# Second cross attention: scores on 32-row bands of one stacked key tile per four heads, natural score matmuls between turned ones

### Which function is being tuned?

```python
def _L1_xattn_ref(x, y, Wq, bq, Wk, bk, Wv, bv, W1, b1, W2, b2):
    ...
    q = (x @ Wq + bq).reshape(B, N, NUM_HEADS, HEAD_DIM)   # (8, 256, 16, 8)
    k = (y @ Wk + bk).reshape(B, M, NUM_HEADS, HEAD_DIM)   # (8, 512, 16, 8)
    v = (y @ Wv + bv).reshape(B, M, NUM_HEADS, HEAD_DIM)
    scale = 1.0 / np.sqrt(HEAD_DIM)
    scores = jnp.einsum('bnhd,bmhd->bhnm', q, k) * scale
    attn = jax.nn.softmax(scores, axis=-1)
    out = jnp.einsum('bhnm,bmhd->bnhd', attn, v).reshape(B, N, IMAGE_DIM)
    h = jax.nn.relu(out @ W1 + b1)
    return h @ W2 + b2

x = x + _L1_xattn_ref(_layernorm(x), ctx_768, ...)
x = x + _L1_ffn_ref(_layernorm(x), ...)
```

### What was edited?

The sixteen key tiles of single heads (two tensors) become one tile of four blocks of 512 columns, one per group, which VectorE writes directly; ScalarE's sixteen copies that scaled the other heads' rows to zero are gone, with their semaphore. Natural and turned score matmuls read only the 32 rows of their head. The eight steps of a group take the heads in the order 0, 1, 2, 3, 0, 2, 1, 3. A natural head that was issued whole after two turned steps is now issued with them: its first 128 query rows between the two matmuls of the even step, its second between those of the odd step, always a head of other rows than the turned one. Its wait for the maximum two heads back stands ahead of the even step's first turned matmul.

```diff
--- before.py
+++ after.py
@@ -133,7 +133,7 @@
 
 
         KH = [first.sb(f"e_k_high{i}", M) for i in range(2)]
-        KS01 = first.sb("e_k_stacked01", 2 * JY * M, f32r)
+        KS = first.sb("e_k_stacked", GY * M, f32r)
         QA = [first.sb(f"e_q_with_max{i}", N, f32r) for i in range(2)]
         identr = first.sb("e_ident", P, f32r)
         ME = [first.sb(f"e_max{i}", NT * JY) for i in range(2)]
@@ -142,7 +142,6 @@
         NMX = [first.sb(f"e_negmax{i}", NT * P, f32r) for i in range(2)]
         PTE = [first.sb(f"e_probsT{i}", 2 * JY * N) for i in range(2)]
 
-        KW = PTE[0]
         bqs_e = first.sb("e_bq_selected", GY)
         US = [first.sb(f"e_outT{i}", N) for i in range(2)]
         RE = first.sb("e_recip", NT * JY)
@@ -185,9 +184,6 @@
         KXH, KXL = fifth.sb("b_kT_high", TK, f32r), fifth.sb("b_kT_low", TK, f32r)
         QXH, QXL = fifth.sb("b_qT_high", N, f32r), fifth.sb("b_qT_low", N, f32r)
         fifth.end()
-        fifth.begin()
-        KS23 = fifth.sb("e_k_stacked23", 2 * JY * M, f32r)
-        fifth.end()
         fifth.keep("fifth_shared")
         mk8, mkb = sb("b_mask", M, u8, parts=1), sb("b_mask_row", M, bf16, parts=1)
         onesrow = sb("a_ones_row", P, parts=1)
@@ -252,7 +248,7 @@
                  "b_s b_max b_exp b_pt b_ptc_dve b_ptc_act b_y "
                  "c_xf experts_r c_lg c_exp c_h c_sg c_h2 c_y c_yd f_xf f_exp f_h f_sg f_up f_h2 f_h2_pool f_y f_yd "
                  "d_xf d_bq d_q d_qc d_k d_kc d_v d_vc d_vo d_voc d_s d_max d_exp d_pt d_ptc_dve d_ptc_act d_y "
-                 "e_constants e_kprep e_k e_kh e_ks e_v e_vc e_xf e_q e_qh e_qs e_qs_late e_s e_max e_t e_qa e_st e_exp e_u e_uc "
+                 "e_constants e_kprep e_k e_kh e_v e_vc e_xf e_q e_qh e_qs e_qs_late e_s e_max e_t e_qa e_st e_exp e_u e_uc "
                  "e_ut e_on e_ot e_otc e_h e_hc e_y").split()
 
         names += "norm_var norm_rstd norm_negmean norm_act norm_xn norm_xt bias_xb experts_xh experts_xl c_done f_done".split()
@@ -280,10 +276,16 @@
         def nth(layers, layer):
             return layers.index(layer) + 1
 
-        def keys(k, a=0, b=M, rows=slice(0, P)):
-
-            k0 = k % (2 * JY) * M
-            return (KS01, KS23)[k // (2 * JY)][rows, k0 + a:k0 + b]
+        def head_rows(k):
+
+            return slice(k % JY * BY, (k % JY + 1) * BY)
+
+        def keys(k, a=0, b=M):
+
+            k0 = k // JY * M
+            return KS[head_rows(k), k0 + a:k0 + b]
+
+        HEAD_OF_STEP = (0, 1, 2, 3, 0, 2, 1, 3)
 
 
         FREE_FROM = 2 * JY * (GY - 2) + JY
@@ -863,20 +865,26 @@
                 mm(pb(4 + g, 0, N), col("ew", "wq", g * P, (g + 1) * P),
                    XF[:, :]).then_inc(S["e_q"], 1)
 
-            def e_scores(k):
+            def e_scores_free(k):
                 g, j = k // JY, k % JY
-
-                pe.wait_ge(S["e_ks"], k + 1)
                 if j == 0 and g < 2:
                     pe.wait_ge(S["e_qs"], g + 1)
                 if j == 0 and g >= 2:
                     pe.wait_ge(S["e_qs_late"], g - 1)
                 if k >= 2:
                     pe.wait_ge(S["e_max"], maxima_done(k - 2))
-                for i in range(NT):
-                    last = mm(PP[k % 2][:, i * M:(i + 1) * M], QS[:, g * N + i * P:g * N + (i + 1) * P],
-                              keys(k))
-                last.then_inc(S["e_s"], 1)
+
+            def e_scores_tile(k, i):
+                g = k // JY
+                last = mm(PP[k % 2][:, i * M:(i + 1) * M], QS[head_rows(k), g * N + i * P:g * N + (i + 1) * P],
+                          keys(k))
+                if i == NT - 1:
+                    last.then_inc(S["e_s"], 1)
+
+            def e_scores(k):
+                e_scores_free(k)
+                for i in range(NT):
+                    e_scores_tile(k, i)
 
             def e_maxima(g):
 
@@ -893,8 +901,9 @@
                               last=i == NT - 1)
                 last.then_inc(S["e_t"], 1)
 
-            def e_turned(g, n):
-                k, j = n // JY, n % JY
+            def e_turned(g, n, beside=None):
+
+                k, j = n // JY, HEAD_OF_STEP[n]
                 u = 2 * JY * g + n
                 if n == 0:
                     pe.wait_ge(S["e_qa"], g + 1)
@@ -904,9 +913,14 @@
                 last_use = max((w for w in range(u) if turned_bank(w) == turned_bank(u)), default=None)
                 if last_use is not None:
                     pe.wait_ge(S["e_exp"], last_use + 1)
+                if beside is not None and n % 2 == 0:
+                    e_scores_free(beside)
                 for q in range(2):
                     mt = 2 * k + q
-                    last = mm(pb(turned_bank(u), q * N, (q + 1) * N), keys(JY * g + j, mt * P, (mt + 1) * P), QA[g % 2][:, :])
+                    last = mm(pb(turned_bank(u), q * N, (q + 1) * N), keys(JY * g + j, mt * P, (mt + 1) * P),
+                              QA[g % 2][head_rows(j), :])
+                    if beside is not None and q == 0:
+                        e_scores_tile(beside, n % 2)
                 last.then_inc(S["e_st"], 1)
 
             def e_weigh(g, mt):
@@ -943,10 +957,8 @@
                 e_scores(k)
             for g in range(GY):
                 for n in range(2 * JY):
-                    e_turned(g, n)
                     k = ahead + JY * g + n // 2
-                    if n % 2 == 1 and k < HY:
-                        e_scores(k)
+                    e_turned(g, n, k if k < HY else None)
                     if n == 2 and g >= 1:
                         e_weigh(g - 1, 2)
                         e_weigh(g - 1, 3)
@@ -1152,9 +1164,6 @@
                     if L == "f":
                         A(UPS[slot][:, 0:N], pb(banks[slot][1], (n - 1) * N, n * N), ACT.Copy).then_inc(S["f_up"], 1)
                     A(SG[slot][:, 0:n * N], pb(banks[slot][0], 0, n * N), ACT.Silu).then_inc(S[f"{L}_sg"], 1)
-                    if L == "c" and q < 2 * (GY - 1):
-                        for k in (2 * q, 2 * q + 1):
-                            e_head_keys(k)
 
             def e_high_keys(g):
                 act.wait_ge(S["e_k"], g + 1)
@@ -1162,11 +1171,6 @@
 
                     act.wait_ge(S["e_kprep"], g)
                 A(KH[g % 2][:, :].bitcast(f32r), pb(KEY_BANKS[g]), ACT.Copy).then_inc(S["e_kh"], 1)
-
-            def e_head_keys(k):
-                g, j = k // JY, k % JY
-                act.wait_ge(S["e_kprep"], g + 2)
-                A(keys(k), KW[:, g * M:(g + 1) * M], ACT.Copy, scale=col("ew", "heads", j, j + 1)).then_inc(S["e_ks"], 1)
 
             e_high_keys(0)
             experts("c", C_INNER)
@@ -1210,8 +1214,6 @@
                 if g >= 2:
                     last = A(QT0[:, cs], q, ACT.Identity, bias=col("ew", "bq", g, g + 1))
                 last.then_inc(S["e_qh"], 1)
-            for k in range(JY * (GY - 1), HY):
-                e_head_keys(k)
 
             def e_with_maxima(g):
                 act.wait_ge(S["e_t"], g + 1)
@@ -1470,7 +1472,7 @@
             def e_whole_keys(g):
 
                 dve.wait_ge(S["e_kh"], g + 1)
-                V.scalar_tensor_tensor(out=KW[:, g * M:(g + 1) * M], in0=KH[g % 2][:, :], scalar=col("ew", "selk"),
+                V.scalar_tensor_tensor(out=KS[:, g * M:(g + 1) * M], in0=KH[g % 2][:, :], scalar=col("ew", "selk"),
                                        in1=pb(KEY_BANKS[g]), op0=ALU.mult, op1=ALU.add).then_inc(S["e_kprep"], 1)
```

### Where does the old version spend its time?

One profiled execution on the slowest core, in us unless ns is written; L12 is line 12 of the kernel. 1 busy time (PEld: TensorE's weight loads), 2 busy tenths in 40 slices (PEclk: granted clock), 3 DMA queues, 4 the chain that ended last, 5 costly groups with the idle time before them and its releaser, 6 DMA issues.

```text
span 178.5 us, 3363 instructions; the slowest of 8 cores (176.2 to 178.5 us)
## 1 busy us (share of the span) xinstructions
PE 165.4 (93%) x1194; PEld 122.9 (69%) x1199; DVE 108.1 (61%) x306; ACT 102.7 (57%) x249; POOL 77.3 (43%) x145
## 2 busy tenths in 40 slices
PE   6779999999998989989999989999999999999992
PEld 2355967677664558949999556547676646599991
DVE  2526667766514656568965744699887311676675
ACT  3248696666832563656985453937767762473330
POOL 3303667666923449936910303499920000133340
PEclk9999999999999999999999999999999999999999
DMA  4999999500000000000000330000000000000001
GB/s 95 175 391 349 322 314 350 198 29 0 0 4 0 0 0 4 0 0 0 4 0 4 123 127 4 0 0 0 0 4 0 0 4 0 0 0 6 0 0 29
DMA packets 2995, 11.31 MB, mean 63 GB/s; under 512 B 322, under 2 KB 1475, under 8 KB 2212
## 3 DMA queue, kind: packets, MB, share of 16 engines
q1 hardware_dynamic: 2980, 11.11, 19.4%
HBM read 10.98 MB, written 0.13 MB: 62 GB/s over the span
## 4 chain that ended last, share of the span: by engine, by line
PE 63%; DVE 14%; ACT 12%; DMA 4%; issue 4%; POOL 1%; SPq 1%; DVEq 0%; ACTq 0%
PE PP L235 58%; ACT a_probs L1019 5%; DVE e_max L1678 5%; DMA a_wqk<-in_wqk 4%; DVE a_qk_low L1295 2%; DVE a_negmax L1327 2%; PE PP L697 2%; ACT a_qk_high L1012 1%; ACT a_probsT L1027 1%; ACT e_probsT L1236 1%; PE PP L534 1%; PE PP L477 1%; DVE pack_start L1496 1%; ACT a_outT L1031 1%; ACT b_values_out L1054 1%
## 5 line engine op out<-in xcount | busy, mean ns | idle before, releaser
L371 POOL TENSOR_TENSOR rstd<-bn_mean_var,minus_half 128x2 f32<-128x2 f32 (+1 forms) x6 | 4.5, 755 | 43.9 <-DVE bn_mean_var L1267 42.4
L235 PE MATMUL PP<-ones_for_clock 128*128 128x512 bf16 x74 | 20.6, 408 | 1.7 <-POOL ones_for_clock L394 1.3
L1236 ACT ACTIVATE e_probsT<-PP 128x512 f32<-128x512 f32 x32 | 17.7, 600 | 6.5 <-PE PP L235 6.1
L1678 DVE TENSOR_REDUCE e_max<-PP 128x2 f32<-128x1024 f32 x16 | 18.9, 1218 | 1.4 <-PE PP L235 1.2
L1019 ACT ACTIVATE a_probs<-PP,a_negmax 128x256 f32<-128x256 f32 x32 | 14.8, 474 | 6.4 <-DVE a_negmax L1327 6.4
L409 POOL TENSOR_SCALAR a_probs<-a_probs,a_recip 128x256 f32<-128x256 f32 x32 | 14.9, 481 | 7.8 <-DVE a_recip L1339 7.6
L1496 DVE SCALAR_TENSOR_TENSOR pack_start<-PP,router,pack_start 128x128 f32<-128x128 f32 x50 | 14.3, 343 | 5.0 <-PE PP L235 4.7
L235 PEld LDWEIGHTS PP<-ones_for_clock 128*128 128x128 bf16 x79 | 7.5, 104 | 10.9 <-issue 4.7
L462 POOL TENSOR_TENSOR hidden<-silu,up 128x256 f32<-128x256 f32 x9 | 6.7, 741 | 14.3 <-ACT silu L1154 14.3
L235 PE MATMUL PP<-e_q_with_max,e_k_stacked 128*128 128x256 f32 x64 | 12.7, 305 | 0.0
L235 PEld LDWEIGHTS PP<-e_q_with_max,e_k_stacked 128*128 128x128 f32 x64 | 9.4, 188 | 4.6 <-ACT e_probsT L1236 3.6
(11 more groups left out here) (271 smaller groups left out, 435.6 us busy)
## 6 DMA issues: line engine op xcount, KB each, us to landing
c_w<-in_w SPq DMA_DIRECT2D x2, 1024.0 KB, 14.5
pack_fw<-in_fw SPq DMA_DIRECT2D x1, 1104.0 KB, 25.9
f_gate<-in_fg SPq DMA_DIRECT2D x1, 1088.0 KB, 15.5
f_up<-in_fu SPq DMA_DIRECT2D x1, 1088.0 KB, 5.3
pack_cw<-in_cw SPq DMA_DIRECT2D x1, 1028.0 KB, 18.2
pack_ew<-in_ew SPq DMA_DIRECT2D x1, 838.0 KB
a_wqk<-in_wqk SPq DMA_DIRECT2D x1, 768.0 KB
pack_aw<-in_aw SPq DMA_DIRECT2D x1, 768.0 KB, 11.3
```

What stands on the lines that cost most here:

```text
L235: return mm_(o, l, r, start=first, stop=last)
L1236: A(PTE[k][:, 2 * j * N:(2 * j + 2) * N], pb(turned_bank(u)), ACT.Exp, scale=1.0 / math.sqrt(EY)).then_inc(S["e_exp"], 1)
L1678: V.tensor_reduce(ME[g % 2][:, :].rearrange("p (t j) -> p t j", j=JY)[:, :, j:j + 1], PP[k % 2][:, :].rearrange("p (t m) -> p t m", m=M), ...
```

### How long did it take before?

| | |
|---|---|
| time, median of 3 runs | 181.01 us (181.0 to 182.14) |
| span of the profiled execution, slowest core | 178.5 us (cores 176.2 to 178.5) |
| median span of die 0, die 1 | 177.2, 177.2 us |
| mean granted TensorE clock | 0.999 to 1.000 on every core |
| busy: PE, DVE, ACT, POOL | 165.4 (93%), 108.1 (61%), 102.7 (57%), 77.3 (43%) us |
| chain that ended last | PE 63%, DVE 14%, ACT 12%, DMA 4%, issue 4% |

### What happened to the run time?

Change in run time: +8.3%.

The changed kernel takes 196.75 us (median of 4 runs) against 181.3 us for the kernel before beside it: a ratio of 1.083, 95% interval 1.076 to 1.089. It is slower. Runs in which one die was over 1% longer than the other at a lower clock are left out of the ratio and of the times of the experiments: here one run of the changed kernel, 214.8 us, whose slower die had mean clocks of 0.77 to 0.79, so that three runs of 195.9 to 197.3 us stand against the 181.3.

A forecast was written before the change was run, and what follows sets the result against it. It took VectorE's maxima, then TensorE for 12.39 us, then VectorE again to bound the kernel around the change. Key copies counted nothing and earlier last maxima 0.8 us: 181.0 - 0.8 = 180.2 us, range 178.6 to 181.6.

The forecast's parts named there:

- strongest way to slower: Heads of layer e: bands do not overlap, earlier wait delays turned work 0.5 us in three groups; 182.5 us, no own chance.
- six weight loads as the floor: TensorE, pair of steps: four turned and two natural matmuls take 0.87 us, about 0.70 with overlap, limited by six loads.
- 0.17 us saved in a pair of steps: TensorE chain of 12.39 us: eight heads lie in it, saving 1.4 us, or 3.4 us if both overlapped fully.
- Little of the overlap reaches the end: VectorE's maxima limit the gain to 2.1 us at most; the earlier wait ties exponentials to VectorE's pace.
- the walk through the waits: Groups 0 and 1 followed through the waits: last maxima released 0.3 to 1.2 us earlier, taken as 0.8 us.
- 135.7 us: Where VectorE's maxima and sums, 21.8 us from 113.97 us, would end, instead of 137.8 us.
- The sixteen key copies are worth nothing: ScalarE copies of 0.72 us: twelve fall into the expert layer, four precede 2.9 us of ScalarE waiting; counted as nothing.

### Why was the prediction wrong?

The forecast was 0.8 us faster; the kernel became about 15 us slower. The main cause is the granted clock of TensorE. With score matmuls over 32 of the 128 rows it fell from 2.4 to 1.2 GHz in the heads of the layer on all eight cores and stayed there for most of it. With the amount and the order of work kept and the height of these matmuls changed (the scores are then sums of two or four heads), 128 rows held 1.00 throughout the heads on all cores, 64 rows lost it for 7 to 10 us on seven cores of eight, and 32 rows for 31 to 38 us on all eight. The old order with 32 rows lost it too (198.9 us on a chip where the kernel before took 185.2), the new order with 128 rows did not (187.0 and 187.7 us).

The step that failed first is a term that the forecast did not have: it put the clock at nothing without a reason. Every duration in it was taken from rows at 2.4 GHz, and its strongest way to slower, 182.5 us, left the clock alone as well. The rows at hand showed mean clock 1.000 and a kernel that puts filler matmuls over 128 rows wherever TensorE might idle, so that the clock is something it works to keep; a change to the height of 96 score matmuls in that stretch had to be asked what it does to it.

Point by point:

1. *Natural and turned matmuls of different heads overlap, with six weight loads as the floor at about 0.70 us, 0.17 us saved in a pair of steps.* The mechanism was right and the size too small. In the first such pair, at 1.00 of the clock, the four turned and two natural matmuls span 1.17 us with 128 rows, from the first start to the last end. With 32 rows they span 0.72 us, as these rows of the changed kernel, on a core that still had its clock, show:

```profile
122.88 0.18 PEld L231 LDWEIGHTS PP<-e_q_with_max,e_k_stacked 32*128 32x128 f32 x1 [1.17 <-issue]
122.91 0.35 PE L231 MATMUL PP<-e_q_with_max,e_k_stacked 32*128 32x256 f32 x1 [0.76 <-DVE e_max L1680]
...
122.91 0.50 PE L231 MATMUL PP<-e_k_stacked,e_q_stacked 32*128 32x512 f32 x1
122.91 0.25 PEld L231 LDWEIGHTS PP<-e_q_with_max,e_k_stacked 32*128 32x128 f32 x2
122.92 0.50 PE L231 MATMUL PP<-e_q_with_max,e_k_stacked 32*128 32x256 f32 x3
123.02 0.18 PEld L231 LDWEIGHTS PP<-e_k_stacked,e_q_stacked 32*128 32x128 f32 x1
123.02 0.18 PEld L231 LDWEIGHTS PP<-e_q_with_max,e_k_stacked 32*128 32x128 f32 x1
...
123.25 0.38 PE L231 MATMUL PP<-e_k_stacked,e_q_stacked 32*128 32x512 f32 x1
```

   The saving is 0.45 us in this pair, and the loads are no floor: the six of them ran from 122.88 to 123.20 us, 0.32 us, overlapping one another and the matmuls. The Trainium skill, page "TensorEngine Tiling (Array Packing)", Key Properties, says that different tiles can execute weight loads and matmuls in parallel; the rows agree.

2. *Little of the overlap reaches the end, since VectorE's maxima and the earlier wait tie the steps.* That little would reach the end was right, the sum was not: the forecast walked groups 0 and 1 through the waits and got the last maxima 0.3 to 1.2 us earlier. With the new order alone, over 128 rows and at full clock, the last one began 25.1 instead of 22.9 us behind the first natural score, 2.2 us later, and the heads took 38.8 instead of 36.6 us up to the first hidden activation. So the walk through the waits is the second step that failed. The first turned matmul started 0.7 us late, behind a maximum that it had not waited for before; another 1.5 us came behind it. That run changed the place of the wait, the interleaving and the order of heads together, and no run parts them. A small slip beside it: the maxima add up to 21.7 us and not 21.8, which its 135.7 us had right.

3. *Switches between 32-row and 128-row matmuls.* The forecast had no such term. From the first natural score to the first turned matmul, 32 or 64 rows took 9.8 us and 128 rows 8.66 us in the new order. In the old order 32 rows took 8.3 us and 128 rows 7.95: the lower height put the maxima off there as well, the sixth from 7.3 to 8.4 us, but the first turned matmul did not wait for it. Behind each change of height the weight loads stand still 0.36 to 0.42 us, which shows in the changed kernel between natural scores and fillers:

```profile
118.54 0.33 PEld L231 LDWEIGHTS PP<-ones_for_clock 128*128 128x128 bf16 x3 [0.36 <-issue]
...
119.30 0.29 PEld L231 LDWEIGHTS PP<-e_k_stacked,e_q_stacked 32*128 32x128 f32 x2 [0.42 <-issue]
```

   The same page and section says that changing the tiling mode drains TensorE; 0.36 to 0.42 us, against at most 0.28 us at these places before, agree.

4. *The sixteen key copies are worth nothing.* Right: 33.2 to 33.3 us from layer c's first expert matmul to layer e's first score with and without them, and, in the new order over 128 rows, 38.8 us for the heads with and without them.

The account of the heads, from the first natural score to the first hidden activation, in means over cores and in us: 36.59 before; the order +2.17; what the lower height adds ahead of the first turned matmul +1.15; behind it, overlap less switches, -0.74, read at 64 rows on the one core that kept its clock (29.36 against 30.10 with 128 rows); that makes 39.17. The rest up to 50.64, 11.5 us, is what the 32-row kernel took longer than that core behind the first turned matmul. This term is the clock, less what overlap at 32 rows would add to that at 64, which no run showed at held clock without extra work.

Cores of one run that kept and lost the clock give its price without that gap. With 40 more filler matmuls over 128 rows seven cores took 47.2 us and the eighth, with 41.0 us at 1.2 GHz, 64.3 us: 17.1 us, or 0.42 us for each. At 64 rows 6.8 and 10.2 us at 1.2 GHz cost 1.7 and 3.0 us, 0.25 to 0.29 us for each. An estimate from these for the 31 to 38 us of the changed kernel is 8 to 16 us, of 14.0 lost.

So the clock is the main cause, and not the only one: on every core that held it with the new order the heads took 38.8 us or more, longer than the 36.6 before. Whether 32 rows would have won at full clock stays open. The nearest that ran, 64 rows on the core that kept its clock, took 2.6 us more for the heads than the kernel before.

### What carries over to other kernels?

Where a kernel keeps the clock with filler matmuls, treat the height of the real matmuls as part of what keeps it: an edit that cuts 128 rows to 32 can save TensorE time and halve its clock, and then the whole stretch pays, the matmuls over 128 rows too (1.07 to 1.94 us for sixteen). Read the granted clock by windows, core by core, before any duration. And a new order with a wait moved ahead of work that did not need it can cost by itself (2.2 us here for both together), to be measured without the rest of the change.

### What did the runs show of the hardware?

- TensorE's busy share does not tell whether it keeps its clock. With fillers of 32 instead of 128 rows behind the first five natural scores TensorE was busy 2.00 of 2.00 us in the stretch in which its clock began to fall to 0.50, and in the changed kernel it stayed at 0.50 through stretches of 4.3 to 5.0 of 5 us. The Trainium skill, page "TensorE: Matmul & The Clock Gate", Part 1, has the gate follow how busy TensorE has been recently. In the profile's busy time the runs differ from that: with all score matmuls over 128 rows a core kept 1.00 through a stretch with 3.78 of 5 us busy, and the changed kernel lost it in one with 4.17 of 5. The measurement decides: the height of the matmuls counted here as well.
- Whether a core loses the clock can hang on little. Eight cores ran one program, the changed kernel with 40 more filler matmuls over 128 rows; seven kept 1.00, one fell to 0.50 and ended 13 us behind the next slowest.
- A second chip, on which four of the experiments ran, granted a third level, 0.81, in the dense expert layer, here with the new order alone over 128 rows:

```profile
90.00:95.00 5.00, 5.00 (x40) 5.00 (x40) 2.25 (x7) 3.07 (x6) 0.00 (x0) 0.81 0.00 0
```

  From the first expert matmul to the first natural score of the cross attention all cores took 35.2 to 35.4 us, against 33.3 where the clock was 1.00. The same page describes a limit to 13/16 of the clock, 0.81, when three cores of a die run dense matmuls. The level in the row agrees. The condition did not suffice: the kernel before and the changed kernel ran the same layer at 1.00 on all eight cores of the first chip.
